# Attention scores of two stacked key heads: contraction over 64 partitions each, with the keys kept once

### What does this kernel compute?

```python
q = (x @ wq).reshape(Bx, Sx, N_HEADS, HEAD_DIM)
k = (x @ wk).reshape(Bx, Sx, N_KV_HEADS, HEAD_DIM)
...
q = _apply_rope(q, cos, sin)
k = _apply_rope(k, cos, sin)
...
scores = jnp.einsum('bshd,bthd->bhst', q, k) * scale
scores = jnp.where(causal[None, None, :, :], scores, jnp.float32(-jnp.inf))
attn = jax.nn.softmax(scores, axis=-1)
out = jnp.einsum('bhst,bthd->bshd', attn, v).reshape(Bx, Sx, Dx)
return out @ wo
```

### What was edited?

`Ks` keeps the stacked keys once, key head 0 in partitions 0 to 63 and key head 1 in 64 to 127. Both kinds of score products take the 64 partitions of their half, of queries and keys alike, instead of all 128. The two evictions that write the keys write into the one copy, and the memset of `Ks` on GpSimd and the waits for it are gone. The orders of jobs stay.

```diff
--- before.py
+++ after.py
@@ -217,7 +217,7 @@
         rope_c, rope_s, q_rot, q_left = sb("rope_c", [P, S]), sb("rope_s", [P, S]), sb("q_rot", [P, S]), sb("q_left", [P, S])
         k_c, k_s, k_rot, k_left = sb("k_c", [P, P]), sb("k_s", [P, P]), sb("k_rot", [P, P]), sb("k_left", [P, P])
         q_parts, k_parts = sb("q_parts", [P, 3, S], BF16), sb("k_parts", [P, 3, P], BF16)
-        Qs, Ks = sb("Qs", [P, NKK, NG, S], BF16), sb("Ks", [P, 2, NKK, S], BF16)
+        Qs, Ks = sb("Qs", [P, NKK, NG, S], BF16), sb("Ks", [P, NKK, S], BF16)
         Vs = sb("Vs", [P, NT, NKV, OW])
 
         negmax, mcast = sb("negmax", [P, 2 * NT, 2, NG]), sb("mcast", [P, 2 * NT, 2, 2, NG], BF16)
@@ -328,7 +328,6 @@
             g.memset(Vs[:], 0.0).then_inc(init, 1)
             pool.wait_ge(init, 4)
             g.memset(Vs[:, :, :, HD:HD + 1], 1.0).then_inc(pads, 1)
-            g.memset(Ks[:].bitcast(F32), 0.0).then_inc(pads, 1)
 
             def first_deviation(h):
                 i = HALF_TILES[h][0]
@@ -444,6 +443,7 @@
 
                 c, i, kk = BANKS.index((n, b)), tile_of(n), GROUPS[n][1]
                 half, heads, w = b % 2, HEADS_IN_BANK[i], P * (i + 1)
+                at = slice(HALF * half, HALF * half + HALF)
                 if c >= MAX_BANKS:
                     pe.wait_ge(mx_red, c - MAX_BANKS + 1)
                 elif c == 2:
@@ -457,7 +457,7 @@
                 bank = max_bank[c % MAX_BANKS][:, 0:heads * w].rearrange("p (h k) -> p h k", h=heads)
                 mm(bank[:, :, P * i:w], ident_bf[:], mask[:, 0:heads, :], start=True, stop=False, skip_group_check=True)
                 for k in range(heads):
-                    last = mm(bank[:, k, :], Qs[:, kk, heads * (b // 2) + k, cols(i)], Ks[:, half, kk, 0:w],
+                    last = mm(bank[:, k, :], Qs[at, kk, heads * (b // 2) + k, cols(i)], Ks[at, kk, 0:w],
                               start=False, stop=True, skip_group_check=True)
                 last.then_inc(mx_mm, 1)
 
@@ -484,7 +484,8 @@
                     pe.wait_ge(exp_done, s - SCORE_BANKS + 1)
                 else:
                     pe.wait_ge(pair_stack, len(PAIRS))
-                mm(ps_s[:, s % SCORE_BANKS, :], Ks[:, half, kk, cols(j)], Qs[:, kk, :, cols(i)], start=True, stop=True).then_inc(sc_mm, 1)
+                at = slice(HALF * half, HALF * half + HALF)
+                mm(ps_s[:, s % SCORE_BANKS, :], Ks[at, kk, cols(j)], Qs[at, kk, :, cols(i)], start=True, stop=True).then_inc(sc_mm, 1)
 
             def values(t, j):
                 i = TILES[t]
@@ -652,9 +653,8 @@
             def low_keys(kk):
 
                 act.wait_ge(con_in, 16)
-                act.wait_ge(pads, 2)
                 act.wait_ge(done[f"K.{kk}"], 1)
-                a.activation(Ks[0:HALF, 0, kk, :].rearrange("p (i t) -> p i t", i=NT), ps_s[0:HALF, :, cols(kk)], ACT.Identity,
+                a.activation(Ks[0:HALF, kk, :].rearrange("p (i t) -> p i t", i=NT), ps_s[0:HALF, :, cols(kk)], ACT.Identity,
                              bias=ones_rows[0:HALF]).then_inc(done[f"Kl.{kk}"], 1)
 
             def pair(h, p):
@@ -816,8 +816,7 @@
 
             def high_keys(kk):
                 dve.wait_ge(done[f"K.{kk}"], 1)
-                dve.wait_ge(pads, 2)
-                v.tensor_scalar(Ks[HALF:P, 1, kk, :].rearrange("p (i t) -> p i t", i=NT), ps_s[HALF:P, :, cols(kk)], ones_rows[HALF:P], None,
+                v.tensor_scalar(Ks[HALF:P, kk, :].rearrange("p (i t) -> p i t", i=NT), ps_s[HALF:P, :, cols(kk)], ones_rows[HALF:P], None,
                                 ALU.add).then_inc(done[f"Kh.{kk}"], 1)
 
             def bias_limits():
@@ -903,7 +902,7 @@
             def logits(t):
                 dve.wait_ge(x_fill[t % 2], filled(f"lg.{t}"))
                 if t == 0:
-                    dve.wait_ge(pads, 4)
+                    dve.wait_ge(pads, 3)
                 v.scalar_tensor_tensor(out=lg[:, t, 0:E], in0=x_bank[t % 2][:, 0:E], scalar=1.0 / X_TOP, in1=rb_s[:],
                                        op0=ALU.mult, op1=ALU.add).then_inc(x_read[t % 2], READERS)
                 dve.wait_ge(x_read[t % 2], filled(f"lg.{t}"))
```

### Where does the old version spend its time?

The page is one execution under the profiler, slowest core; times in us unless marked ns, Lnnn a source line. Parts: engine busy times, 40 slices in busy tenths (PEclk is TensorE's granted clock), DMA queues, the critical chain, the costliest instruction groups (busy, mean ns, idle before and its releaser), DMA issues.

```text
span 130.7 us, 3103 instructions; the slowest of 8 cores (127.9 to 130.7 us)
## 1 busy us (share of the span) xinstructions
PE 111.5 (85%) x748; PEld 62.5 (48%) x748; DVE 93.9 (72%) x272; ACT 87.0 (67%) x165; POOL 41.3 (32%) x50
## 2 busy tenths in 40 slices
PE   5747965799999999998999778669999999999860
PEld 1223843366433424434333445444467867676650
DVE  0351682859999999999987637577328997878882
ACT  0023278675599998788877532759799879999900
POOL 6440000000030303020334621108485494767600
PEclk9975799869999999999999999975799999999999
DMA  2899986000000000000000000000000000000002
GB/s 65 135 257 309 338 263 264 10 3 0 5 0 0 5 0 0 3 0 5 0 0 3 5 0 0 5 0 0 5 0 0 3 3 5 0 0 0 0 5 80
DMA packets 2608, 5.79 MB, mean 44 GB/s; under 512 B 656, under 2 KB 2080, under 8 KB 2336
## 3 DMA queue, kind: packets, MB, share of 16 engines
q1 hardware_dynamic: 2592, 5.60, 14.8%
HBM read 5.33 MB, written 0.26 MB: 43 GB/s over the span
## 4 chain that ended last, share of the span: by engine, by line
PE 51%; DVE 17%; issue 11%; DMA 11%; SPq 5%; DVEq 1%; POOL 1%; POOLq 0%
PE ps_s L559 16%; DMA gub_s<-gate_up_b 11%; PE ps_s L440 5%; PE ps_m L611 5%; DVE negmax L863 5%; PE ps_s L487 3%; PE ps_o L501 3%; PE ps_x L611 3%; PE ps_m L460 3%; PE ps_o L611 2%; PE ps_m L458 2%; PE ps_s L460 1%; DVE acc L957 1%; DVE gu_lo L855 1%; DVE Qs L870 1%
## 5 line engine op out<-in xcount | busy, mean ns | idle before, releaser
L361 POOL TENSOR_SCALAR low<-low 128x512 f32<-128x512 f32 x16 | 23.8, 1485 | 16.1 <-ACT low L731 15.9
L346 POOL TENSOR_SCALAR_AFFINE_SELECT probs<-probs 128x1024 f32<-128x1024 f32 x8 | 8.8, 1104 | 51.9 <-ACT probs L689 51.9
L689 ACT ACTIVATE probs<-ps_s 128x512 f32<-128x512 f32 x40 | 21.4, 599 | 2.8 <-PE ps_s L487 2.4
L559 PE MATMUL ps_s<-x2hl,gu_hi 128*128 128x512 f16 (+2 forms) x72 | 21.6, 390 | 0.6 <-DVE x2hl L832 0.6
L863 DVE TENSOR_REDUCE negmax<-ps_m 128x1 f32<-128x512 f32 (+3 forms) x30 | 18.4, 636 | 1.5 <-PE ps_m L460 1.2
L731 ACT ACTIVATE low<-ps_s,up_b,w_neg 128x512 f32<-128x512 f32 (+2 forms) x18 | 13.0, 722 | 3.6 <-PE ps_s L559 3.6
L559 PE MATMUL ps_s<-x2hl,gu_lo 128*128 128x512 f16 (+2 forms) x36 | 13.9, 387 | 0.0
L721 ACT ACTIVATE glu<-ps_s,gate_b,w_neg 128x512 f32<-128x512 f32 (+2 forms) x18 | 13.0, 722 | 0.9
L945 DVE SCALAR_TENSOR_TENSOR acts<-low,glu 128x512 f32<-128x512 f32 x16 | 10.9, 683 | 2.6 <-ACT glu L736 2.5
L487 PE MATMUL ps_s<-Qs,Ks 128*128 128x512 bf16 x40 | 12.6, 380 | 0.0
L736 ACT ACTIVATE glu<-glu,limit 128x512 f32<-128x512 f32 x16 | 11.4, 715 | 0.5
(11 more groups left out here) (170 smaller groups left out, 196.2 us busy)
## 6 DMA issues: line engine op xcount, KB each, us to landing
gu_s<-gate_up SPq DMA_DIRECT2D x1, 2048.0 KB, 16.3
dn_s<-down SPq DMA_DIRECT2D x1, 1024.0 KB, 15.7
selq_s<-sel_q SPq DMA_DIRECT2D x1, 768.0 KB, 10.3
con<-consts SPq DMA_DIRECT2D x1, 640.5 KB, 7.9
X<-x SPq DMA_DIRECT2D x2, 128.0 KB, 3.4
out<-y_out SPq DMA_DIRECT2D x4, 64.0 KB, 1.6
selk_s<-sel_k SPq DMA_DIRECT2D x1, 192.0 KB, 8.0
w_s<-w_qkv SPq DMA_DIRECT2D x1, 176.0 KB, 4.3
```

Of the source, the lines that this page charges most:

```text
L361: g.tensor_scalar(low[:, e % RING], low[:, e % RING], 2 * LIMIT, None, ALU.min).then_inc(clip_done, 1)
L559: last = mm(bank[:, at], w[:, e, which, :], x2hl[:, xp, at], start=(k == 0), stop=(k == 2))
L689: a.activation(probs[:, slot(t, j), kk, half, :], ps_s[:, s % SCORE_BANKS, :], ACT.Exp).then_inc(exp_done, 1)
```

### How long did it take before?

| | before |
|---|---|
| time, median of 3 runs | 131.14 us (131.03 to 131.23) |
| span of the profiled execution, slowest core | 130.7 us (cores 127.9 to 130.7 us) |
| TensorE (PE) busy | 111.5 us, 85% of the span |
| VectorE (DVE) busy | 93.9 us, 72% |
| ScalarE (ACT) busy | 87.0 us, 67% |
| GpSimd (POOL) busy | 41.3 us, 32% |
| score products for the maxima (L460) and for the exponentials (L487) | 64 and 40 |

### What was expected?

The prediction took VectorE to bound the attention up to 63 us and TensorE from 63.7 us. It summed 131.14 - 0.65 = 130.5 us, other terms counted as nothing, with 129.3 to 131.9 us in 8 cases of 10.

### What happened to the run time?

Change in run time: +1.6%.

| | before | after |
|---|---|---|
| time, median of 5 runs each | 131.21 us (131.03 to 131.79) | 136.36 us (133.05 to 145.39) |
| ratio | | 1.0159, 95% interval 1.0085 to 1.0234 |
| profiled execution: time, slowest span | 130.7 us span | 133.12 us, 131.6 us span |
| TensorE, VectorE, ScalarE busy | 111.5, 93.9, 87.0 us | 115.0, 94.1, 87.1 us |
| TensorE's share of the chain of waits (core 1 before, core 6 after) | 51% | 66% |

The kernel became slower, and its time began to scatter. Ratios, here and in the experiments, leave out the executions in which a few cores stand far out (here 136.36, 143.96 and 145.39 us, with single cores at a mean granted clock of 0.92 down to 0.84), so this one is the lower end of the loss. The device time lies about 1.5 us above the span of the slowest core.

The account below looks back on a forecast made before the run.

Parts of the forecast that it names:

- No single product gets shorter: Attention score products: a matmul contracting over 64 rows streams as many columns as before, so none gets shorter.
- Products in disjoint halves run together: Attention: a score product of half 0 and the next of half 1, in different banks, can run beside each other.
- The gain of 3 x 0.22 = 0.65 us: From 63.7 us, three stretches of exponent scores on TensorE's path each hold one pair that can overlap, saving 0.22 us.
- Ahead of 63 us I count nothing, VectorE ends last: Attention up to 63 us: work ends with VectorE, whose row maxima gate the next banks; gain counted as nothing.
- The cost of the switch: Switching between 128-row masks and 64-row products, on 24 or more switches, could make the kernel slower; no size; slower overall 0.22.
- VectorE hides much of it: Claim that VectorE's work covers much of the cost of switching between 128-row masks and 64-row products; no size given.
- The clock as the strongest way to the other side: After the attention's thin end, half-array matmuls and shorter bursts could bring the clock's fall earlier; slower overall 0.22.
- The price, 132.1 us: Time if the clock falls: 2 us more at half clock in TensorE-bound work loses 1 us, with nothing gained.
- The memset: The 0.95 us memset of the keys on GpSimd goes, but GpSimd idles 1.95 us behind it; worth 0.

### Why was the prediction wrong?

**The main cause.** The products for the row maxima of the first of the eight groups (8 of 44 banks of maxima, at about 20 to 31 us of the span) now contract over 64 rows between products over 128. Where TensorE's clock falls to 1.2 GHz in that stretch, this makes the fall dearer, and with these products the falls are longer; the time is that of the slowest of eight cores. With those 8 products alone over 64 rows the kernel took 135.37 us against 131.78 us, and 11 of 40 cores had a mean granted clock under 0.93, of the kernel before 0 of 200; after the full change it is 9 of 40. With all the others over 64 rows and these over 128, the ratio was 1.0019 (0.9980 to 1.0057). Three things add up or cancel:

- *The waits at the change of row size, at half clock.* A bank took 0.76 us instead of 0.54. On cores with 6.8 us at half clock the attention (from the last load that VectorE waits for to the first transposition of heads) took 43.54 us with the first group's maxima over 64 rows, and 43.55 us with a one-column product of zeros over 64 rows in each of the 8 banks and all else over 128; it was 41.99 us before. That is 1.55 us. At the full clock the same waits cost next to nothing there (41.33 us by the medians in both runs against 41.29 us).
- *Longer falls.* With the first group's maxima over 64 rows single cores were at half clock for 13.6 us and took 45.9 us for the attention. The waits alone don't do that: with the one-column products 2 of 32 core spans lay above 131 us and no mean clock under 0.93, with the 64-row maxima 20 of 40 spans did. With products of zeros on the other 64 rows beside them, none of 32 spans and no such clock came up. Both runs point to the rows left idle. But products of zeros over 64 rows at the start of the kernel did not hold its clock down (mean granted clock 0.965 against 0.953), so what exactly lengthens the falls isn't shown.
- *The later groups.* They cost the cores at the full clock 0.8 us in the attention (42.11 us against 41.29 us), and a shorter fall of the clock behind the attention gave about as much back.

**Step by step.**

- *"No single product gets shorter" was right.* The 512-column score product takes 381 ns in the mean after and 380 ns before.
- *"Products in disjoint halves run together" was right.* At 41.52 us of core 0 after the change a maximum product of one half and a score product of the other start together. The Trainium skill, "TensorE: Matmul & The Clock Gate", Part 3, says so of separate row groups, and the trace agrees.
- *The gain of 3 x 0.22 = 0.65 us was mis-sized.* On core 0 the three stretches took 0.74 + 0.72 + 0.51 = 1.97 us before (distances of starts) and 0.61 + 0.62 + 0.54 = 1.77 us after: 0.20 us, because each stretch now has waits on entering and leaving the 64-row products. And none of it reached the end: from the first transposition to the filler behind the third stretch it was 70.94 - 62.13 = 8.81 us before and 71.57 - 62.60 = 8.97 us after. With the exponent scores alone changed the ratio was 0.9995 (0.9965 to 1.0025).
- *"Ahead of 63 us I count nothing, VectorE ends last" failed.* It looked at what TensorE would save and not at what it would come to cost. TensorE had little slack: with 0.19 us more for a bank it became the one that ends last, and its share of the chain rose from 51 to 66% (slowest core of each profile). On core 0 the last of the loads that VectorE waits for came 0.39 us earlier after (20.46 against 20.85 us), yet the first transposition of heads came 0.47 us later (62.60 against 62.13 us): 0.86 us lost in the attention on a core whose clock didn't fall there. Nor was there nothing to gain ahead of 63 us: with the exponent scores alone over 64 rows the same stretch took 40.97 us against 41.29 us.
- *The cost of the switch was named, for 24 or more switches, and not priced, and the step "VectorE hides much of it" failed.* The 44 banks have two switches each, and at the 0.10 us measured at the full clock that is an estimate of 8.8 us of TensorE. VectorE hid most of that, not all: with all maxima over 64 rows and the exponent scores over 128 the attention took 43.13 us against 41.29 us on cores at the full clock, 1.8 us more, and 42.14 us with the exponent scores over 64 rows as well. In the first group it is hidden at the full clock and not at half clock, where TensorE stands alone in the chain. The Trainium skill, "TensorEngine Tiling (Array Packing)", Key Properties, states that changing the tiling mode drains the engine. By that rule the change would be slower; the trace agrees, with about 0.10 us for each switch at the full clock.
- *The clock as the strongest way to the other side was the right mechanism at the wrong place.* It was looked for behind the attention, at 85 to 95 us. There the fall became shorter: over 80 to 100 us all eight cores were granted 0.91 after, and six of eight 0.83 before. The loss came at 20 to 36 us, where the kernel before also had cores at half clock (granted 0.83 to 0.91 over 20 to 40 us on four of eight). The price, 132.1 us, was a fall 2 us longer; in the run with the first group alone over 64 rows the worst core was at half clock for 13.6 us against 6.8 us before. The Trainium skill, "TensorE: Matmul & The Clock Gate", Part 1, says that the gate follows how busy the engine has been. The recorded busy time doesn't bear that out here: in the run just named TensorE was recorded busy in all of 24 to 34 us on core 1, and the clock stayed at 0.50. The ends of products in these records are modelled, so waits inside such a stretch may be hidden.
- *The memset was worth nothing, as said*: GpSimd idles in front of its next job with it and without it.

**What stays open.** Single executions ran to 141 to 145 us, with one or two cores at a mean clock of 0.84 to 0.87: 2 of 5 with the full change, 3 of 10 with the first group left over 128 rows, and one that looks otherwise (four cores of one die together, 137.9 us) with a mere filler in the kernel before. No trace holds one, so how such a core stays at half clock for so long isn't shown; as they came without the first group's products over 64 rows too, the main cause above doesn't cover them. The two runs that take the waits and the idle rows apart have 4 executions each, and their times don't add up to one sum: the slowest core's span rose by 1.5 us with the one-column products and by 0.2 us with the other rows at work, though the second has the waits as well. The sizes at half clock come from single cores of one execution each. Why the maxima alone cost more than the whole change is told only as far as the attention goes (43.13 against 42.14 us).

### What carries over to other kernels?

A product over 64 rows between products over 128 saves nothing by itself and costs a wait at each end, since its weights are no longer loaded behind the product before it: 0.1 us each here. What gained a little here were the score products that stand two or three together in alternating halves and different banks (0.3 us in the attention), and the time didn't show even that. Before a change that makes TensorE's work lighter or patchier, look in the windows of all cores for stretches where the granted clock is already at half: there the waits cost most, and the slowest core sets the time.

### What was not expected of the hardware?

- The switch between 128-row and 64-row products costs about 0.10 us in either direction at 2.4 GHz, 0.11 to 0.13 us at 1.2 GHz (bank of mask and product: 0.54 to 0.76 us). One column over 64 rows is enough to trigger both.
- A weight load over 64 rows takes as long as one over 128 (0.09 against 0.10 us).
- In eight of the attention's products the rows left idle went with longer falls of the clock: 0.66 over 20 to 40 us on the worst core with half of the array idle in them, 0.91 with products of zeros beside them, and 0.83 with the same waits and products over all rows. Eleven products of zeros over 64 rows at the start went with no lower clock.
- TensorE can be recorded busy for 10 us without a break and stay at 1.2 GHz (24 to 34 us on the worst core of that run).
